# Front work of three batches' feed-forward placed inside the last attention phase

**Profile.** How to read it: one execution, slowest core, us unless ns; L and a number is a source line. 1 busy time by engine, 2 the same in 40 slices (tenths; PEclk the granted TensorE clock), 3 DMA queues, 4 the chain that set the end, 5 groups by cost and what they waited for, 6 DMA issues and landing times. The chain is left out here.

```text
span 753.9 us, 15919 instructions
## 1 busy us (share of the span) xinstructions
PE 607.5 (81%) x6060; PEld 245.6 (33%) x6060; DVE 479.7 (64%) x1128; ACT 494.4 (66%) x762; POOL 325.2 (43%) x427
## 2 busy tenths in 40 slices
PE   4787788800777998989898898998998898879996
PEld 2333333300322222323322323222222222247774
DVE  4668776799156889579798986798991000043441
ACT  3576766520466886778788787887878888723332
POOL 2378776750499681546773554866000000010000
PEclk9988888965789998999999999999999999959999
DMA  7022143451001235321307303123227320012110
GB/s 204 1 84 83 44 144 107 149 186 42 3 1 35 52 69 101 86 47 39 78 13 148 91 17 83 39 48 85 47 58 129 87 67 21 2 30 57 54 31 28
DMA packets 30688, 50.68 MB, mean 67 GB/s; under 512 B 2928, under 2 KB 22416, under 8 KB 27536
## 3 DMA queue, kind: packets, MB, share of 16 engines
q1 hardware_dynamic: 30608, 49.63, 26.0%
HBM read 36.47 MB, written 13.11 MB: 66 GB/s over the span
## 5 line engine op out<-in xcount | busy, mean ns | idle before, releaser
L1179 ACT ACTIVATE probs<-ps_s 128x1024 f32<-128x1024 f32 (+3 forms) x352 | 268.1, 817 | 37.9 <-PE ps_s L1065 36.2
L351 DVE MATCH_REPLACE8 index<-best,index 128x256 f32<-128x256 f32 (+7 forms) x256 | 188.0, 741 | 0.0
L348 DVE MAX8 best<-index 128x8 f32<-128x256 f32 (+7 forms) x256 | 180.3, 745 | 10.8 <-DVEq L206 10.7
L1081 PE MATMUL ps_o<-probs,v_op 128*9 128x512 f32 (+3 forms) x1536 | 162.4, 496 | 5.8 <-ACT out_t L1186 5.4
L1061 PE MATMUL ps_s<-hidden_t,identb 64*64 64x512 bf16 (+3 forms) x1408 | 121.7, 344 | 31.0 <-ACT probs L1179 26.9
L268 PE MATMUL dots_ps<-idx 64*128 64x512 f32 (+3 forms) x384 | 95.0, 573 | 36.5 <-ACT relu L279 33.2
L1065 PE MATMUL ps_s<-q_op,k_op 51*64 51x512 bf16 (+3 forms) x1408 | 117.1, 330 | 0.0
L327 POOL TENSOR_TENSOR index<-index,relu 128x512 f32<-128x512 f32 (+3 forms) x108 | 109.1, 1010 | 9.0
L279 ACT ACTIVATE relu<-dots_ps 128x1024 f32<-128x1024 f32 (+3 forms) x96 | 78.0, 813 | 50.9 <-PE dots_ps L268 37.9
L1061 PEld LDWEIGHTS ps_s<-hidden_t,identb 64*64 64x64 bf16 x1408 | 40.9, 106 | 153.1 <-ACT probs L1179 93.1
L1288 DVE RECIPROCAL recip<-ps_t 128x16 f32<-128x16 f32 x32 | 8.2, 255 | 125.8 <-PE ps_t L1096 125.8
(11 more groups left out here) (97 smaller groups left out, 694.4 us busy)
## 6 DMA issues: line engine op xcount, KB each, us to landing
q_op<-q_parts SPq DMA_DIRECT2D x32, 192.0 KB
k_op<-k_parts SPq DMA_DIRECT2D x32, 192.0 KB
index_rows<-kept SPq DMA_DIRECT2D x6, 768.0 KB, 4.4
q_op<-q_parts SPq DMA_DIRECT2D x32, 128.0 KB
k_op<-k_parts SPq DMA_DIRECT2D x32, 128.0 KB
q_parts<-parts SPq DMA_DIRECT2D x8, 384.0 KB, 2.7
k_parts<-parts SPq DMA_DIRECT2D x8, 384.0 KB, 2.6
idx<-index_rows SPq DMA_DIRECT2D x6, 512.0 KB, 7.7
```

The source lines that it names most:

```text
L348: chain.mark(nc.vector.max(self.best[:, e], scores))
L351: chain.mark(nc.vector.match_replace(scores, self.best[:, e], scores, TAKEN))
L1081: last = nc.tensor.matmul(ps_o[VW * hl:VW * hl + DK + 1, t0 - BANK * g:BANK], v_op[:, b % 2, j, HL * hg + hl, :], probs[:, k % PB, hl, 0:w ...
L1179: nc.scalar.activation(probs[:, k % PB, 2 * p:2 * p + 2, 0:wd], pair_banks[(2 * k + p) % banks][:, :, 0:wd], ACT.Exp, scale=LOGIT_SCALE).t ...
```

**Old kernel.**

| | before |
|---|---|
| median of 3 runs | 757.02 us (756.3 to 760.14) |
| profiled execution, its time / span | 755.72 us / 753.9 us |
| TensorE / ScalarE / VectorE / GpSimd busy | 607.5 / 494.4 / 479.7 / 325.2 us |
| TensorE / ScalarE / VectorE busy in 600 to 620 us (last attention phase) | 18.18 / 16.37 / 1.10 us of 20 |
| the same in 680 to 700 us and in 700 to 720 us (finishing phase) | 19.14 / 7.62 / 9.22 us of 20 |
| granted TensorE clock in 660 to 670, 670 to 680, 680 to 700 us | 0.52, 0.62, 1.00 |

**Task.**

```python
def _layernorm(x, axis=-1, eps=1e-05):
    m = jnp.mean(x, axis=axis, keepdims=True)
    v = jnp.var(x, axis=axis, keepdims=True)
    return (x - m) / jnp.sqrt(v + eps)

# x: 4 batches x 1024 x 128, float32; 16 heads of 8; hidden width 512
    ...
    dots = jnp.einsum('bthd,bsd->bths', iq, ik)
    index_scores = jnp.sum(jax.nn.relu(dots) * iw[..., None], axis=2)
    masked_scores = jnp.where(causal[None], -1000000000.0, index_scores)
    _, top_idx = jax.lax.top_k(masked_scores, TOP_K)          # TOP_K = 64
    ...
    logits = jnp.einsum('bhtd,bhsd->bhts', Q, K) / jnp.sqrt(jnp.float32(D_K)) + bias
    attn = jax.nn.softmax(logits, axis=-1)
    out = jnp.einsum('bhts,bhsd->bhtd', attn, V)
    out = out.transpose(0, 2, 1, 3).reshape(B, S, D)
    return out @ wo_w.T
    ...
    h = jax.nn.gelu(jnp.einsum('bse,eh->bsh', x, w1) + b1, approximate=False)
    return jnp.einsum('bsh,he->bse', h, w2) + b2
    ...
    x = x + _L0_attn_ref(_layernorm(x, axis=-1), ...)
    x = x + _L0_ffn_ref(_layernorm(x, axis=-1), ...)
```

**Change tried.** The turn of the attention output, its product with `wo`, the residual, the normalisation and the second turn of halves 0 to 5 (three batches) stand in the steps of the last attention batch, at steps 5 + 7n, 7 + 7n and 10 + 7n of 48, and use the bank `ps_t` in turn with the turns of the output. There VectorE does the copies that ScalarE did. The normalised, turned halves wait in tiles that the selection used before (`idx`, `index`). `finish_all` keeps the front of the last two halves and has the wide products of all eight, over six banks in turn instead of four, with two buffers for the hidden values. The normalisation of an attention output in the last batch comes one step earlier in VectorE's program. In the last part of the diff, which is `finish_all`, the removed lines are left out: they are the old body, printed above.

```diff
--- before.py
+++ after.py
@@ -872,7 +872,124 @@
+HALVES = 2 * B
+FRONTED = HALVES - 2
+STAGES = [(what, n) for n in range(FRONTED) for what in ("attn", "proj", "xn")]
+STAGES += [("attn", FRONTED), ("proj", FRONTED), ("attn", FRONTED + 1), ("proj", FRONTED + 1),
+           ("xn", FRONTED), ("xn", FRONTED + 1)]
+STAGE_NO = {stage: x for x, stage in enumerate(STAGES)}
+X_AT = {0: (2,), 1: (3, 4), 2: (5,), 3: (6, 7)}
+FRONT_AT = {5 + 7 * n + step: (what, n) for n in range(FRONTED) for step, what in ((0, "attn"), (2, "proj"), (5, "xn"))}
+
+class Front:
...
+        self.x2 = index[:, 0:HALVES * BANK].rearrange("p (n j d) -> p n j d", n=HALVES, d=D)
+        self.xT = idx[:].rearrange("p a (g t) -> p (a g) t", g=GROUPS)
+        self.oT = sb("oTf", [P, BANK])
...

...
-                    ffn.load_rows(sp, t, 0, half)
-                batch(B - 1, False, False, maxima)
+                for n in range(2):
+                    ffn.load_rows(sp, t, n)
+                for hg in range(HG):
+                    if maxima:
+                        for g in range(GROUPS):
+                            load_maxima(B - 1, hg, g)
+                    for n in X_AT.get(hg, ()):
+
+                        sp.wait_ge(front.s_read, STAGE_NO["proj", n - 2] + 1)
+                        ffn.load_rows(sp, t, n)
+                    if hg + 2 < HG:
+                        sp.wait_ge(s_sc, NPAIR * (B - 1) + (NPAIR // HG) * (hg + 1))
+                        load_head_group(sp, t, q_op, k_op, s_qk, B - 1, hg + 2)
 
             with sp.If(exact < 1):
...
                 last.then_inc(s_pv, 1)
 
-            def turn_out(b, n, more=False):
+            def turn_out(b, n, more=False, stages=0):
                 pe.wait_ge(s_oc, NGRP * b + n + 1)
+                if stages:
+                    pe.wait_ge(front.s_read, stages)
                 if n:
...
+                outs = stages = 0
                 for k in range(NSTEP):
 
                     if k + 2 < NSTEP:
@@ -1151,8 +1281,20 @@
                     if k in TURNS:
                         turn_selection(b, TURNS[k][1], NGRP * b)
                     if k - 1 in GROUP_END:
-                        turn_out(b, GROUP_END.index(k - 1))
-                turn_out(b, NGRP - 1)
+                        turn_out(b, outs, stages=stages)
+                        outs += 1
+                    if k in FRONT_AT:
+                        what, n = FRONT_AT[k]
+
+                        pe.wait_ge(s_norm, NGRP * b + outs)
+                        if what == "attn":
+                            front.turn_attn(pe, ps_t, n)
+                        elif what == "proj":
+                            front.project(pe, ps_t, n)
+                        else:
+                            front.turn_xn(pe, ps_t, n)
+                        stages += 1
...
+            pool.wait_ge(front.s_pow, 1)
+            for n in range(FRONTED):
+                front.inverse_root(pool, n)
...
             def last_batch(exact_maxima):
                 chain.restart()
+                front_chain.restart()
+
+                def maxima_of(k):
+                    if exact_maxima and k < NSTEP and STEPS[k][2] == 0:
+                        maxima(B - 1, GROUPS * STEPS[k][0] + STEPS[k][1])
+
+                maxima_of(0)
                 for k in range(NSTEP):
-                    hg, g, j = STEPS[k]
-                    if j == 0 and exact_maxima:
-                        maxima(B - 1, GROUPS * hg + g)
+                    maxima_of(k + 2)
                     if k in TURNS:
                         take_turned(B - 1, TURNS[k][0])
-                    if k - 2 in GROUP_END:
-                        normalise(B - 1, GROUP_END.index(k - 2))
+                    if k - 1 in GROUP_END:
+                        normalise(B - 1, GROUP_END.index(k - 1))
+                    if k in FRONT_AT:
+                        what, n = FRONT_AT[k]
+                        if what == "attn":
+                            front.copy_attn(dve, ps_t[:], n)
+                        elif what == "proj":
+                            front.residual(dve, front_chain, ps_t[:], n)
+                            front.norm(dve, front_chain, n)
+                        else:
+                            front.copy_xn(dve, ps_t[:], n)
                 normalise(B - 1, NGRP - 1)
...
@@ -1372,213 +1534,110 @@
             return ctx.enter_context(nc.semaphore(name))
         NT, NH = ffn.NT, ffn.NH
+        RING = 6
+        h = sb("h", [P, 2, NH, BANK], F32)
         res = sb("res", [P, 2, NT, D], F32)
         ps = ctx.enter_context(nc.psum_tensor("psf", [P, 8, BANK], F32))
+        out_bank, front_bank = ps[:, RING], ps[:, RING + 1]
         s_h = sem("hidden_products")
         s_g = sem("gelu_done")
         s_y = sem("ffn_products")
         s_res = sem("result_ready")
+        s_st = [sem(f"result_stored{e}") for e in range(2)]
         block = ctx.enter_context(nc.Block())
         @block.sync
         def _(sp):
+            for n in range(HALVES):
+                sp.wait_ge(s_res, n + 1)
+                sp.dma_start(t["out"][n // 2, n % 2], res[:, n % 2]).then_inc(s_st[n % 2], 16)
+            for e in range(2):
+                sp.wait_ge(s_st[e], 16 * B)
         @block.tensor
         def _(pe):
+            def hidden(n, parts):
+                if n >= HALVES:
+                    return
+                for m in parts:
+                    i = NH * n + m
+                    if i >= RING:
+                        pe.wait_ge(s_g, i - RING + 1)
+                    if n >= FRONTED and m == 0:
+                        pe.wait_ge(front.s_read, STAGE_NO["xn", n] + 1)
+                    nc.tensor.matmul(ps[:, i % RING], ffn.w1[:, P * m:P * (m + 1)], front.xT[:, n % FRONTED],
+                                     start=True, stop=True).then_inc(s_h, 1)
+            def output(n):
+                if n:
+                    pe.wait_ge(s_res, n)
+                pe.wait_ge(s_g, NH * n + NH)
                 for j in range(NT):
                     for m in range(NH):
+                        last = nc.tensor.matmul(out_bank[:, P * j:P * (j + 1)], h[:, n % 2, m, P * j:P * (j + 1)],
+                                                ffn.w2[:, m], start=(m == 0), stop=(m == NH - 1))
+                last.then_inc(s_y, 1)
+            hidden(0, range(NH))
+            for n in range(HALVES):
+                hidden(n + 1, range(0, 2))
+                if n < 2:
+                    front.turn_attn(pe, front_bank, FRONTED + n)
+                elif n == 2:
+                    front.turn_xn(pe, front_bank, FRONTED)
+                output(n)
+                hidden(n + 1, range(2, NH))
+                if n < 2:
+                    front.project(pe, front_bank, FRONTED + n)
+                elif n == 2:
+                    front.turn_xn(pe, front_bank, FRONTED + 1)
         @block.scalar
         def _(act):
+            for n in range(HALVES):
+                if n >= 2:
+                    act.wait_ge(s_y, n - 1)
+                for m in range(NH):
+                    act.wait_ge(s_h, NH * n + m + 1)
+                    nc.scalar.activation(h[:, n % 2, m], ps[:, (NH * n + m) % RING], ACT.Gelu,
+                                         bias=ffn.b1[:, m:m + 1]).then_inc(s_g, 1)
         @block.gpsimd
         def _(pool):
+            for n in range(FRONTED, HALVES):
+                front.inverse_root(pool, n)
         @block.vector
         def _(dve):
+            chain = Chain(dve, front.s_chain)
+            def result(n):
+                dve.wait_ge(s_y, n + 1)
                 if n >= 2:
+                    dve.wait_ge(s_st[n % 2], 16 * (n // 2))
+                nc.vector.tensor_tensor(res[:, n % 2].rearrange("p j d -> p (j d)"), out_bank,
+                                        front.x2[:, n].rearrange("p j d -> p (j d)"), ALU.add).then_inc(s_res, 1)
+            chain.restart()
+            front.copy_attn(dve, front_bank, FRONTED)
+            result(0)
+            front.residual(dve, chain, front_bank, FRONTED)
+            front.norm(dve, chain, FRONTED)
+            front.copy_attn(dve, front_bank, FRONTED + 1)
+            result(1)
+            front.residual(dve, chain, front_bank, FRONTED + 1)
+            front.copy_xn(dve, front_bank, FRONTED)
+            front.norm(dve, chain, FRONTED + 1)
+            result(2)
+            front.copy_xn(dve, front_bank, FRONTED + 1)
+            for n in range(3, HALVES):
+                result(n)
```

More of the change, by code:

```diff
@@ new lines, with __init__, sb, sem @@
+class Front:
+    def __init__(self, nc, ctx, ident, rows, idx, index, ffn):
+        def sb(name, shape):
+            return ctx.enter_context(nc.sbuf_tensor(name, shape, F32))
+        def sem(name):
+            return ctx.enter_context(nc.semaphore(name))
+        self.nc, self.ident, self.rows, self.ffn = nc, ident, rows, ffn
+        self.NT = ffn.NT
+        self.x2 = index[:, 0:HALVES * BANK].rearrange("p (n j d) -> p n j d", n=HALVES, d=D)
```

(171 more changed lines are left out.)

33 lines of the change are left out of this document (6 added, 27 removed).

**Outcome.** Run time went down by 1.3%.

The changed kernel took 747.11 us (746.2 to 747.39, 4 runs) against 756.66 us (756.21 to 760.14) of the kernel before on the same chip: a ratio of 0.9867, with a 95% interval of 0.9837 to 0.9897. It is 9.5 us faster, by medians; the profiled execution had a span of 745.4 us against 753.9.

What follows compares the result with a forecast made beforehand. The prediction took TensorE to set the pace in both stretches. From 757 us, 20 saved in the finishing phase and 14.5 added in the attention phase gave 751.5 us; it predicted 751 us, range 744 to 757.5.

Steps and rivals of the forecast that it cites:

- TensorE bounds both phases: Last attention phase and finishing phase: TensorE sets the pace, busy 18.18 us of 20 and 19.14 us of 20.
- What the attention phase would pay: Last attention phase: 6 x 2.3 = 14 us of moved TensorE work finds little room; +14.5 us in all.
- The wait at four pieces right behind a turn of the attention output: Last attention phase, four steps: moved work must wait for the normalisation, about 0.9 us each, 3.6 us.
- 3 us would be absorbed: Last attention phase: 3 us of the moved TensorE work absorbed, outside the 5.4 us wait for the copied output.
- ScalarE as an equal limit, without slack: Attention phase, wide step: two exponents of 1.037 us take about what its products take on TensorE; neither has slack.
- What the finishing phase would save: Finishing phase: 72 us after the change against 92.4, 20 us less.
- the half without a front: Finishing phase: 7.5 us left for one half once its front of 2.3 us is gone, eight times.
- The period of 10 us a half: Finishing phase before the change: half a batch takes 10 us, as three batches take 60.
- The fronts of the two halves that stay: Finishing phase: output product and two turns of the two halves not moved add 4.6 us.
- the rise of the clock: Finishing phase opening: hidden products start at once, with about 3 us more lost to the clock.
- VectorE's and GpSimd's chain between output product and second turn: Attention phase: both engines nearly idle; their chain of about 5 us fits between the steps that need it.
- The strongest way to slower: Attention phase: moved pieces break the logits' lead, 0.7 us at each of 18 placements; +28 against -20, 765 us; slower 0.07.

**Why the prediction was right, and where it was off.**

Main cause. The kernel is 9.5 us faster because TensorE stands still less in the finishing phase, in two places. The larger part is the order of its products: two hidden products of the next half now stand between the last hidden product of a half and its output products, and cover the last Gelu. That took 0.83 us of stall out of each half that still has a whole front (9.61 to 8.78 us), and 6.5 us in all behind the first output products, as the kernel with the new finishing phase and nothing moved shows. The banks and ScalarE's copies don't explain the 0.83 us, by the runs with four banks and by the trace of before; the old order was not put back alone. The second part is the opening: 10.65 us before the first hidden product in which TensorE stood in gaps and ran at the lower of its two clocks (granted clock 0.52 in 660 to 670 us). Moving the fronts of three halves took it away, for 5.7 us net of what they cost in the attention phase. Moving three further halves, as the change does, lost 2.5 us again. So 6.5 + 5.7 - 2.5 = 9.7 us, which is what the two stretches fell by (174.1 to 164.4 us).

By whole kernels the split looks different: with the new finishing phase and nothing moved the two stretches took 170.4 us, 3.7 us less than before, and with three halves moved 161.9 us, 8.5 us less again. That is because the kernel with nothing moved opens 2.1 us worse than the kernel before and took 0.7 us more in the attention stretch, which the move then gives back.

- TensorE bounds both phases: right. Its busy time grew by 13.4 us in the attention stretch and fell by 18.0 us in the finishing stretch, where part of the old work had run at the lower clock.
- What the attention phase would pay: predicted +14.5 us, measured +16.3. The work was right (14 against 13.4). The wait at four pieces right behind a turn of the attention output was foreseen at 3.6 us and was 2.8; a fifth wait for the normalised attention output, 0.9 us, and two for the normalised half, 0.9 us together, were not foreseen and made it 4.6. The step that missed is that 3 us would be absorbed: TensorE's other waits fell by only 1.7 us (7.3 us idle before, 10.2 with 4.6 of new waits).
- ScalarE as an equal limit, without slack: half wrong. Its wait for logits grew (3.7 to 9.2 us ahead of the widest exponents), and TensorE set the pace but for 4.1 us of waits for the copied output. With nine of the moved pieces placed a step later the stretch was 2.0 us shorter, and TensorE idled 2.1 us less in it.
- What the finishing phase would save: predicted 20 us, measured 25.7 us from TensorE's first work to the end (92.4 to 66.65). The term that was mis-sized most is the half without a front, 7.5 us predicted and 7.01 measured, 3.9 us over eight halves. The period of 10 us a half was taken from three batches in 60 us and was 9.61 us by the starts of the output products; taking a front of 2.3 us off it leaves 7.7, where the prediction put 7.5; and 0.83 us of the period was stall, which the prediction counted as work that stays. It went with the new order, as a half with its whole front then took 8.78 us. So the larger part of the gain isn't in the prediction's mechanism. The fronts of the two halves that stay cost 2 x 1.77 = 3.5 us and not 4.6, and the rise of the clock about 2 and not 3: the first six hidden products lasted 7.4 us against 5.2 at full clock.
- The sum, 751 us against 747.1, is in the range, with one error, 5.7 us too little saved, partly covered by the other, 1.8 us too little paid. The prediction priced a front at 2.3 us in both places and so had no reason to doubt the later halves. It costs 1.77 us between the wide products and 2.7 us in the attention phase: 0.5 us more because each of its three pieces takes longer there (a turn 0.59 us to the next start against 0.44), and 0.5 us of waits.
- VectorE's and GpSimd's chain between output product and second turn: foreseen to fit between the steps, and it nearly did, with 0.9 us of wait in two places.
- The strongest way to slower, 0.7 us of stall at each of 18 placements: it didn't happen, at 2.9 us more idle time in all. Its +28 us doesn't come out of its terms either: 14 + 18 x 0.7 is 26.6 us.
- The six banks and the second hidden buffer of the new finishing phase bring nothing: with four banks and one buffer the two stretches took 164.4 us as with six and two, and with three halves moved a half with its front still took 8.78 us.

On placing work of one phase into another, the Trainium skill's page Perfetto Trace Analysis (section Optimization Strategy) says that performance may improve where regimes with different most-contended engines are interleaved. The traces agree from the other side: TensorE was busy 70.7 us of 78.0 in the one and is the limit in the other too, and moving more than the three halves that empty the opening lost 2.5 / 3 = 0.8 us a half.

**What to carry to other kernels.**

When two neighbouring phases have the same limiting engine, move into the first only as much as keeps that engine busy from the second's first instant. Here three halves were enough, and each further half cost 2.7 us to save about 1.9; zero, three and six were run, and nothing between. Price moved work at both ends by start-to-start times, since a short piece between foreign products costs more than the same piece in its own stream. Before adding banks or buffers, look at what stands between the last product and the wait: with two independent products ahead of it the stall was gone, with four banks as with six. And when a part of a change is run alone, check that the rest of that kernel is as good as before: here the part that removed 6.5 us of stall showed as 3.7 us.

**What the hardware showed unexpectedly.**

- The same pieces cost TensorE different times by their neighbours: a turn of a half took 0.59 us to the next start between logits and value products, 0.44 us between the wide products; the output product 1.09 against 0.89 us. The Trainium skill's page TensorE: Matmul & The Clock Gate (section Step-by-step: what each phase is for) says that the drain of one matmul overlaps the fill of the next when they come back to back. Whether that overlap is smaller where the stream changes, no run here shows.
- After the same idle gap of 3.5 to 3.7 us the clock rose from its lower level at different times: the same six hidden products took 6.89, 7.52, 8.07, 8.12 and 8.24 us in five kernels that open the finishing phase alike. Differences under about 1.4 us between kernels with such an opening are therefore not to be read from one trace.
